# A hand-ordered eight-core graph network kernel: the order of steps is new from the second sample's first layer on

## The chip, the cores and the metric

The kernel runs on the 8 cores of one Trainium2 chip. Every core runs the same program on its own four of the 32 samples; nothing is exchanged between cores. The metric is the device time in microseconds (us) of the slowest core, and the median of several executions is quoted.

## The reference, cut to what matters

Four layers work on x (32 samples of 256 nodes by 512 features), each on the normalised and rectified x, and each adds its result to x. The adjacency adj is 256 x 256.

```python
h = relu(layernorm(x)); x = x + L0(h)    # attention over the 512 columns, weights wq, wk, adj
h = relu(layernorm(x)); x = x + L1(h)    # two kernels over the 256 nodes, below
h = relu(layernorm(x)); x = x + (adj*adj applied to h) + bias
h = relu(layernorm(x)); x = x + L3(h)    # as L1, other weights

# L1 and L3
z_l, z_g, v = h @ W_lang.T, h @ W_grav.T, h @ W_V.T
A_l = relu(cosine(z_l, z_l)) * not_eye
A_g = exp(-squared_distance(z_g) / (2 sigma^2)) * not_eye
K = w * row_normalised(A_l * adj) + (1 - w) * row_normalised(A_g * adj)
out = (K @ v) @ W_O.T
```

## The kernel before, in words

A core works on its four samples in two pairs: samples a and b first, then A and B, which reuse the buffers of a and b. Each sample passes layers 0 to 3. TensorE works in half precision on a high and a low part of every operand, so a product is three matmuls, and after most products ScalarE writes the high part and VectorE the low part.

The program is cut into steps, and a table called ORDER (lines 42 to 94) lists for each engine and for the queue of loads which steps it issues and in which order. `run` (line 461) walks this list. Nothing else sets the order: every engine is in order, so a step that waits holds everything listed behind it on its engine.

A step's name is the sample, the layer, the step and a number. a1G0 is the first half of the grav projection of sample a in layer 1. The steps that are spoken of:

- T turns the normalised x; G and L are the projections with W_grav and W_lang (line 663, 24 matmuls a half); GG and GL are the two Gram matrices (lines 683 to 691); TG and TL add the turned halves (line 707); RL turns the inverse norms (line 717); V are quarters of the product with V and O (line 736); KT turns K (line 746); Y applies K (line 549); S is layer 2 (line 549, 12 matmuls of 512 columns).
- QA, AH, QK, AT and OT are layer 0 on TensorE: the q and k columns, adj times h, the rows of k, the four attention tiles and the turning of the result.
- On VectorE, BS and ST are the statistics of the layer norm, H the low part of h (line 1072 in layer 0, line 1077 in layer 2), RW, RL, BG and K build the kernel K from the Gram matrices (lines 1184 to 1220), E the exponentials, Y and S the additions to x. UV on ScalarE is the exponentials ahead of attention (lines 890 to 894). AB on GpSimd adds the bias of layer 2 (line 1409).
- W steps belong to the weights. The layer-3 weights are late: they come in tiles of 128 x 512 through two buffers, once for their largest value (LX, then MX on VectorE, line 1274) and once more for the split into high and low (LS, then HI on ScalarE, line 1031, and LO on VectorE, line 1333). A load waits until the tile two loads ahead is used. W5 is lang3, W6 grav3 and W4 vo3, the product of V and O, which is first stored to DRAM (VO) and read back.
- The late scale chain: MX steps give one maximum a tile, W3MF (line 1293) reduces them, W3BC in the load queue writes 1.5 KB to DRAM, waits for it, and reads it back broadcast to all partitions (lines 519 to 525), and W3SC on VectorE (lines 1306 to 1309) waits for those rows and makes the scale. Every LS load and every HI step of the late weights waits for that scale. W3FA (lines 1343 to 1359) makes the factors of layer 3 from it.

Of the kernel before, what the change touches and what calls it, by code (L numbers as in the profile page):

```python
# [41 lines left out]
ORDER = {  # L42
    "load": """
        W0M0 W0A W1M0 a0X b0X W0M1 W1M1 W2M0 W2M1 W3M0 W3M1 W4M0 W4M1 W5M0 W5M1 W5LX0 W5LX1 W5LX2 W5LX3 W6LX0
        A0X W6LX1 W4VO0 W4VO1 W6LX2 W6LX3 B0X W4LX0 W4LX1 W4LX2 W4LX3 W3BC W5LS0 W5LS1 W5LS2 W0B W5LS3 W6LS0
# [4 lines left out]
        b0OT a1L0 a1L1 a1GG b1T a1GL a1TG a1V0 a1TL a1RL a1V1 b1G0 a1KT a1V2 a1V3 b1G1 a1Y0 a1Y1 b1L0 b1L1  # L50
        b1GG b1GL b1TG b1V0 b1TL b1RL A0QA A0AH0 a2S A0AH1 b1V1 b1KT b1V2 b1V3 A0QK b1Y0 b1Y1 B0QA B0AH0 B0AH1
        a3T a3G0 a3G1 b2S B0QK a3L0 a3L1 a3GG b3T a3GL b3G0 b3G1 a3TG a3V0 a3TL a3RL a3V1 b3L0 b3L1 a3KT a3V2
        a3V3 b3GG b3GL a3Y0 a3Y1 b3TG b3V0 A0AT0 b3TL b3RL A0AT1 A0AT2 A0AT3 b3V1 A0OT b3KT b3V2 b3V3 b3Y0
        b3Y1 A1T B0AT0 B0AT1 B0AT2 B0AT3 A1G0 B0OT A1G1 A1L0 A1L1 A1GG A1GL B1T A1TG A1V0 A1TL A1RL B1G0 B1G1
        A1V1 A1KT A1V2 A1V3 B1L0 A1Y0 A1Y1 B1L1 B1GG B1GL B1TG B1V0 B1TL B1RL A2S B1V1 B1KT B1V2 B1V3 B1Y0 A3T
        B1Y1 A3G0 A3G1 A3L0 B2S A3L1 A3GG A3GL B3T A3TG A3V0 A3TL B3G0 A3RL B3G1 B3L0 B3L1 B3GG B3GL A3V1 B3TG
        B3V0 B3TL B3RL B3V1 A3KT A3V2 A3V3 B3KT B3V2 B3V3 A3Y0 A3Y1 B3Y0 B3Y1""",
    "act": """
        W0C W0AD a0H0 a0N0 a0H1 a0N1 a0QK W0EX a0AH0 a0AH1 W3CO0 W3CO1 a0UV W1HI0 W1HI1 W3CO2 W3CO3 a0EV0
        a0EV1 W2HI0 a0EH0 a0EV2 a0EH1 a0EV3 a0EH2 b0H0 a0EH3 b0N0 W2HI1 W3HI0 W3HI1 W4CO0 b0H1 b0N1 a0OM0  # L60
        W4CO1 a0OM1 a0AT0 a0AT1 W4CO2 W0SH W4CO3 b0QK a1N0 b0AH0 a1N1 b0AH1 a1T0 a1T1 b0UV b0EV0 b0EV1 b0EH0
        b0EV2 b0EH1 b0EV3 b0EH2 b0EH3 a1G0 b0OM0 b0OM1 a1G1 b0AT0 b0AT1 A0H0 a1L0 A0N0 A0H1 A0N1 a1L1 b1N0
        b1N1 b1T0 b1T1 a1CG a1CL a1EG a1KL a1V0 B0H0 B0N0 B0H1 a1KT b1G0 a1V1 b1G1 b1L0 a2H0 a2N0 b1L1 W5HI0
        b1CG b1CL W5HI1 a2H1 a2N1 A0QK b1EG W5HI2 b1KL A0AH0 W5HI3 A0AH1 b1V0 b1KT b1V1 W6HI0 B0N1 W6HI1 A0UV
        B0QK W6HI2 a3N0 a3N1 W6HI3 a3T0 a3T1 B0AH0 b2H0 b2N0 b2H1 W4HI0 B0AH1 A0EV0 a3G0 A0EV1 b2N1 W4HI1 a3G1
        a3L0 b3N0 b3N1 a3L1 B0UV b3T0 b3T1 W4HI2 W4HI3 a3CG A0EH0 A0EV2 A0EH1 a3CL b3G0 A0EV3 b3G1 A0EH2 a3EG
        b3L0 a3KL A0EH3 a3V0 B0EV0 b3L1 a3KT a3V1 b3CG b3CL B0EV1 B0EH0 B0EV2 B0EH1 a3ST b3EG b3KL A0OM0 A0OM1
        b3V0 A0AT0 A0AT1 B0EV3 b3KT b3V1 A1N0 A1N1 A1T0 A1T1 B0EH2 B0EH3 B0OM0 B0OM1 b3ST B0AT0 B0AT1 A1G0
        A1G1 A1L0 B1N0 B1N1 A1L1 A1CG A1CL B1T0 B1T1 B1G0 A1EG A1KL B1G1 A1V0 A1KT A1V1 B1L0 B1L1 A2H0 A2N0
        B1CG B1CL A2H1 A2N1 B1EG B1KL B1V0 B1KT B1V1 A3N0 A3N1 A3T0 A3T1 A3G0 B2H0 B2N0 B2H1 B2N1 A3G1 A3L0  # L70
        A3L1 B3N0 B3N1 A3CG A3CL B3T0 B3T1 A3EG A3KL B3G0 B3G1 B3L0 B3L1 B3CG B3CL A3V0 B3EG B3KL B3V0 A3KT
        A3V1 B3KT B3V1 A3ST B3ST""",
    "dve": """
        W0MF W0SC a0BS0 a0BS1 a0ST W0AD b0BS0 b0BS1 a0H0 a0H1 a0QM W1MX0 W1MX1 a0AH0 a0AH1 W2MX0 W2MX1 W1MF
        a0Q W3MX0 W1SC W1LO0 W1LO1 W3MX1 a0E0 b0ST a0E1 W2MF a0E2 a0E3 W2LO0 W2SC a0E4 b0H0 W5MX0 W2LO1 a0RS
        a0OM0 W3LO0 a0OM1 W5MX1 W5MX2 a0X0 a0X1 b0H1 a1BS0 a1BS1 a1ST W3LO1 W5MX3 A0BS0 b0QM A0BS1 b0AH0 b0AH1
        A0ST b0Q a1T0 a1T1 W1FA b0E0 b0E1 b0E2 b0E3 W6MX0 b0E4 W6MX1 b0RS b0OM0 b0OM1 a1G0 W6MX2 b0X0 b1BS0
        b0X1 b1BS1 a1G1 b1ST a1L0 a1L1 B0BS0 B0BS1 B0ST a1DG W6MX3 W4MX0 a1DL b1T0 b1T1 a1RW a1RL a1BG a1K
        W4MX1 a1V0 W4MX2 a1KT a1V1 W4MX3 W3MF B0H0 A0H0 A0H1 a1Y0 a1Y1 a2BS0 a2BS1 a2ST W3SC b1G0 b1G1 b1L0
        b1L1 b1DG W5LO0 b1DL W5LO1 b1RW b1RL b1BG A0QM a2H0 a2H1 W5LO2 a2S0 a2S1 a3BS0 b1K a3BS1 W5LO3 A0AH0  # L80
        b1V0 A0AH1 b1KT b1V1 W6LO0 A0Q W6LO1 B0H1 a3ST b1Y0 b1Y1 b2BS0 b2BS1 b2ST W6LO2 W6LO3 a3T0 a3T1 W4LO0
        B0QM B0AH0 b2H0 b2H1 B0AH1 b2S0 b2S1 A0E0 b3BS0 b3BS1 b3ST a3G0 B0Q a3G1 W4LO1 a3L0 a3L1 W3FA a3DG
        b3T0 b3T1 A0E1 W4LO2 W4LO3 a3DL A0E2 a3RW a3RL a3BG A0E3 a3K a3V0 b3G0 b3G1 b3L0 b3L1 B0E0 a3KT a3V1
        b3DG b3DL a3Y0 a3Y1 B0E1 b3RW A0E4 b3RL b3BG A0RS A0OM0 A0OM1 b3K b3V0 A0X0 A0X1 A1BS0 A1BS1 b3KT b3V1
        A1ST B0E2 b3Y0 b3Y1 B0E3 B0E4 B0RS A1T0 A1T1 B0OM0 B0OM1 B0X0 B0X1 B1BS0 B1BS1 B1ST A1G0 A1G1 A1L0
        A1L1 A1DG A1DL B1T0 B1T1 A1RW A1RL A1BG A1K A1V0 A1KT A1V1 B1G0 B1G1 B1L0 A1Y0 A1Y1 A2BS0 A2BS1 A2ST
        B1L1 B1DG B1DL A2H0 A2H1 B1RW B1RL B1BG A2S0 B1K A2S1 A3BS0 A3BS1 A3ST B1V0 B1KT B1V1 A3T0 A3T1 B1Y0
        B1Y1 B2BS0 B2BS1 B2ST B2H0 A3G0 B2H1 A3G1 A3L0 B2S0 B2S1 B3BS0 B3BS1 B3ST A3L1 A3DG A3DL B3T0 B3T1
        A3RW A3RL A3BG B3G0 B3G1 B3L0 B3L1 B3DG B3DL A3K A3V0 B3RW B3RL B3BG B3K A3KT A3V1 B3V0 B3KT B3V1 A3Y0
        A3Y1 B3Y0 B3Y1""",  # L90
# [1379 lines left out]
```

How the kernel before makes its waits and increments, by code:

```python
    def link(self, eng, ins, slot, sample):  # L118
        self.n[slot] += 1
        ins.then_inc(self[slot], 1)
        eng.wait_ge(self[slot], self.at(sample, self.n[slot]))
# [350 lines left out]
            def load(s, j, layer, n):  # L472
                if later(j):
                    sp.wait_ge(x1_done[s], x1_done.at(j, 0))
                sp.dma_start(xin[s][:], x_dram[2 * j + s]).then_inc(xin_landed[s], 16)
# [11 lines left out]
            def load_bias(s, j, layer, n):  # L488
                sp.wait_ge(c_landed, 16)
                sp.dma_start(bias_row[:], bias2.partition_broadcast(P)).then_inc(c_landed, 16)
# [7 lines left out]
                def step(s, j, k, part):  # L499
                    name = MATS[k + 1]
                    n = LATE_LOADS.index(of_matrix(kind, name, part))
                    if n > 1:
                        last = LATE_LOADS[n - 2]
                        m, p = MATS[int(last[1]) + 1], int(last[-1])
                        if last[2:4] == "LX" and kind == "LS":
                            sp.wait_ge(scaled, LATE_SET + 1)
                        elif last[2:4] == "LX":
                            sp.wait_ge(*max_of(of_matrix("MX", m, p)))
                        else:
                            sp.wait_ge(*low_of(m, p))
                    if name == "vo3":
                        sp.wait_ge(vo3_stored, 16 * 2)
                    sp.dma_start(late_tile[n % 2][:], late_matrices[name][part * P:(part + 1) * P, :]).then_inc(
                        late_landed[n % 2], 16)
```

## Time and profile before

| | |
|---|---|
| device time, 3 runs | median 316.38 us (315.51 to 329.82) |
| the profiled execution | 317.4 us |
| its spans, first to last instruction | 315.6 us on core 0, the slowest; 311.6 us on core 2, the shortest; medians of the dies 313.8 and 314.1 us |
| busy on core 0 | TensorE 286.6 us (91%), VectorE 228.7 (72%), ScalarE 162.6 (52%), GpSimd 40.9 (13%) |
| mean granted TensorE clock | 0.983 on core 0, 0.978 to 0.989 over the cores |

The profiled execution took 317.4 us for a span of 315.6 us, so 1.8 us lie around the span. A view of the trace gives the start and length of instructions in us from the span's start; idle time ahead of one stands in brackets with what ended it. The clock is a share of full speed: 1.00 is 2.4 GHz, and a stretch wholly at 1.2 GHz reads 0.50.

### The profile page before, as it was taken

What the parts mean: (1) busy time and instruction counts of PE and PEld (TensorE: products, weight loads), DVE (VectorE), ACT (ScalarE), POOL (GpSimd) and SP (SyncE); (2) the same over time, 40 slices, a digit from 0 to 9 for tenths busy, and PEclk for the clock granted to TensorE, in tenths of its full rate; (3) what the DMA queues carried; (4) which work ended last, traced back from release to release, by engine and by line L of the source; (5) the groups of instructions that cost most, each with busy time, mean ns of one, the idle gap of its engine ahead of it and who ended that gap; (6) DMA issues with size and microseconds to landing.
All of it is one profiled execution on the core that took longest, in us unless ns stands there. A gap on an engine that the chain in (4) does not pass through costs nothing.

```text
span 315.6 us, 5406 instructions; the slowest of 8 cores (311.6 to 315.6 us)
## 1 busy us (share of the span) xinstructions
PE 286.6 (91%) x2079; PEld 206.4 (65%) x2079; DVE 228.7 (72%) x624; ACT 162.6 (52%) x288; POOL 40.9 (13%) x61
## 2 busy tenths in 40 slices
...
GB/s 145 302 331 252 4 33 135 167 35 126 74 35 9 84 98 36 34 101 69 33 3 2 0 69 1 0 69 0 2 0 2 2 0 2 0 3 0 2 0 133
DMA packets 10377, 18.89 MB, mean 60 GB/s; under 512 B 1136, under 2 KB 1520, under 8 KB 10352
## 3 DMA queue, kind: packets, MB, share of 16 engines
...
## 4 chain that ended last, share of the span: by engine, by line
PE 59%; DVE 15%; issue 8%; DMA 7%; ACT 6%; POOL 3%; SPq 1%; DVEq 0%; ACTq 0%; POOLq 0%
PE bank_b L663 11%; PE bank_a L663 7%; PE bank_a L736 7%; PE bank_b L813 6%; PE bank_a L549 5%; DMA zz_a<-o 4%; PE bank_b L736 4%; PE bank_b L549 2%; DVE stats_a L1053 2%; DMA xin_b<-x 1%; POOL rstd_a L1381 1%; DVE stats_b L1053 1%; PE bank_a L707 1%; PE bank_b L609 1%; PE bank_a L609 1%
## 5 line engine op out<-in xcount | busy, mean ns | idle before, releaser
L663 PE MATMUL bank_a<-hT_a,w_grav_h 128*128 128x256 f16 x128 | 21.8, 273 | 0.7 <-ACT hT_a L933 0.7
L942 ACT ACTIVATE zz_b<-bank_b 128x512 f16<-128x512 f32 x16 | 9.4, 594 | 25.1 <-PE bank_b L663 25.1
L663 PE MATMUL bank_b<-hT_b,w_grav_h 128*128 128x256 f16 x128 | 21.9, 273 | 0.1
L663 PE MATMUL bank_a<-hT_a,w_lang_h 128*128 128x256 f16 x128 | 21.8, 273 | 0.0
L663 PE MATMUL bank_b<-hT_b,w_lang_h 128*128 128x256 f16 x128 | 21.8, 273 | 0.0
L736 PE MATMUL bank_b<-w_vo_h,hT_b 128*128 128x512 f16 x64 | 21.0, 379 | 0.0
L736 PE MATMUL bank_a<-w_vo_h,hT_a 128*128 128x512 f16 x64 | 21.0, 379 | 0.0
L1381 POOL TENSOR_TENSOR rstd_a<-var_in_a,minus_half 128x2 f32<-128x2 f32 x8 | 6.9, 867 | 101.2 <-DVE var_in_a L1064 101.2
L942 ACT ACTIVATE zz_a<-bank_a 128x512 f16<-128x512 f32 x16 | 9.4, 592 | 16.3 <-PE bank_a L663 16.3
L1381 POOL TENSOR_TENSOR rstd_b<-var_in_b,minus_half 128x2 f32<-128x2 f32 x8 | 6.7, 832 | 72.6 <-DVE var_in_b L1064 72.6
L663 PE MATMUL bank_a<-hT_a,w_lang_l 128*128 128x256 f16 x64 | 14.4, 273 | 0.0
L663 PE MATMUL bank_a<-hT_a,w_grav_l 128*128 128x256 f16 x64 | 14.4, 273 | 0.0
L663 PE MATMUL bank_b<-hT_b,w_lang_l 128*128 128x256 f16 x64 | 14.4, 273 | 0.0
L663 PE MATMUL bank_b<-hT_b,w_grav_l 128*128 128x256 f16 x64 | 14.4, 272 | 0.0
L813 PE MATMUL bank_b<-E_b 128*128 128x512 f32 x32 | 14.3, 596 | 0.0
L663 PEld LDWEIGHTS bank_a<-hT_a,w_grav_h 128*128 128x128 f16 x128 | 12.5, 98 | 2.5 <-issue 0.9
L663 PEld LDWEIGHTS bank_b<-hT_b,w_grav_h 128*128 128x128 f16 x128 | 12.5, 98 | 2.0 <-issue 0.4
L663 PEld LDWEIGHTS bank_b<-hT_b,w_lang_h 128*128 128x128 f16 x128 | 12.5, 98 | 1.9
L549 PE MATMUL bank_b<-vh_b,zz_b 128*128 128x512 f16 x32 | 10.2, 380 | 3.8 <-DVE zz_b L1227 3.8
L663 PEld LDWEIGHTS bank_a<-hT_a,w_lang_h 128*128 128x128 f16 x128 | 12.5, 98 | 1.5
L1147 DVE SCALAR_TENSOR_TENSOR zz_b<-bank_b,zz_b 128x512 f16<-128x512 f32 x16 | 11.0, 686 | 3.5 <-ACT zz_b L942 3.5
L1147 DVE SCALAR_TENSOR_TENSOR zz_a<-bank_a,zz_a 128x512 f16<-128x512 f32 x16 | 11.0, 685 | 2.7 <-ACT zz_a L942 2.6
(308 smaller groups left out, 802.1 us busy)
## 6 DMA issues: line engine op xcount, KB each, us to landing
late_tile<-lang SPq DMA_DIRECT2D x8, 256.0 KB, 3.0
late_tile<-grav SPq DMA_DIRECT2D x8, 256.0 KB, 2.8
late_tile<-late_vo SPq DMA_DIRECT2D x8, 256.0 KB, 3.0
...
```

Source lines behind the costliest of these rows:

```text
L549: mm = pe.matmul(to, left(a, t), right(b, t), start=start and n == 0, stop=stop and n == len(sums) - 1, skip_group_check=shared)
L609: pe.matmul(bank[s][mt][:, 0:C + 1], left, PT[s][0][:, nt, 0:C + 1], start=nt == 0, stop=False)
L663: mm = pe.matmul(to, w[a][:, dt, et * P:(et + 1) * P], hT[s][part][:, dt, :], start=part == 0 and b == 0 and e == 0 and n == 0, stop=part ...
L707: mm = pe.matmul(to[:, nt * C + mt * P:nt * C + (mt + 1) * P], half[s][:, mt, nt * P:(nt + 1) * P], ident[:], is_transpose=True, start=Fal ...
L736: mm = pe.matmul(bank[s][1 + half][:], hT[s][a][:, dt, half * P:(half + 1) * P], w[b][:, dt, :], start=dt == 0 and a == b, stop=dt == DT - ...
L813: mm = pe.matmul(bank[1][product_bank(tile)][:], staging[wv][kt // 2][:, kt % 2, dt * P:(dt + 1) * P], staging[wo][kt // 2][:, kt % 2, :], ...
L942: act.activation(z[s][0][:, 2 * half:2 * half + 2, :], bank[s][b0 + half][:], ACT.Copy, scale=1.0 / H_SCALE).then_inc(zh_done[s], 1)
L1053: a = dve.bn_stats(stats[s][:, f, ct, :], (xin if f else xs)[s][:, ct, :])
L1147: dve.scalar_tensor_tensor(z[s][1][:, 2 * half:2 * half + 2, :], bank[s][b0 + half][:], 1.0 / H_SCALE, z[s][0][:, 2 * half:2 * half + 2, : ...
L1381: pool.tensor_tensor(rstd[s][:, f, :], var_in[s][:, f, :], minus_half[:], ALU.pow).then_inc(done[s], 1)
```

## The change

Only ORDER is changed. All five lists (load, pe, act, dve, pool) have the same steps as before in another order, from about b0OT, the end of sample b's layer 0, on. No step's code, buffer, semaphore or shape differs. One line of the table, as the diff shows it:

```diff
-        A0X W6LX1 W4VO0 W4VO1 W6LX2 W6LX3 B0X W4LX0 W4LX1 W4LX2 W4LX3 W3BC W5LS0 W5LS1 W5LS2 W0B W5LS3 W6LS0
+        A0X W6LX1 W0B W4VO0 W6LX2 W6LX3 W4VO1 W4LX0 W4LX1 W4LX2 W4LX3 B0X W3BC W5LS0 W5LS1 W5LS2 W5LS3 W6LS0
```

On the load queue (SyncE) this moves the following. late_vo is vo3 in DRAM, xin_b<-x is B0X, the input of sample B, and bias_row is W0B.

```order
 L514 DMA late_tile<-grav 128x512
+L491 DMA bias_row<-bias 128x512
 L530 DMA late_vo<-h_b 128x2x512
+L514 DMA late_tile<-grav 128x512 x2
 L530 DMA late_vo<-hT_b 128x2x512
-L514 DMA late_tile<-grav 128x512 x2
+L514 DMA late_tile<-late_vo 128x512 x4
 L476 DMA xin_b<-x 128x2x512
-L514 DMA late_tile<-late_vo 128x512 x4
 L522 DMA late_abs_max<-abs_max 128x3
 L525 DMA late_rows<-late_abs_max 128x384
```

The four loads of vo3 for its maxima now stand ahead of the input of sample B, which waits for sample b's layer 0; the second half of the store stands behind two grav loads, and the bias has moved up.

On VectorE, around the scale chain. Before, abs_max<-part_max is W3MF and scratch<-late_rows the first row of W3SC:

```order
L1274 TENSOR_REDUCE part_max<-late_tile 128x1
L1293 TENSOR_REDUCE abs_max<-part_max 128x3
L1072 SCALAR_TENSOR_TENSOR h_b<-tmp_b,h_b 128x512
L1072 SCALAR_TENSOR_TENSOR h_a<-tmp_a,h_a 128x512 x2
L1241 SCALAR_TENSOR_TENSOR xs_a<-bank_a,v_unscale,xs_a 128x512 x2
L1053 BN_STATS stats_a<-xs_a 128x6 x2
L1061 BN_AGGR mv_a<-stats_a 128x2 x2
L1063 TENSOR_SCALAR minus_mean_a<-mv_a 128x2
L1064 TENSOR_SCALAR var_in_a<-mv_a 128x2
L1306 TENSOR_REDUCE scratch<-late_rows 128x3
```

Now W3MF stands here, right behind a1DG:

```order
L1163 SCALAR_TENSOR_TENSOR diag,dgg_a<-bank_a,ident 128x128 x2
L1167 TENSOR_SCALAR bg_a<-dgg_a,two_c 128x2
L1274 TENSOR_REDUCE part_max<-late_tile 128x1 x2
L1293 TENSOR_REDUCE abs_max<-part_max 128x3
L1175 SCALAR_TENSOR_TENSOR diag,dgl_a<-zz_a,ident 128x128 x2
L1178 TENSOR_SCALAR nrm_a<-dgl_a,norm_floor 128x2
L1072 SCALAR_TENSOR_TENSOR h_a<-tmp_a,h_a 128x512
L1139 SCALAR_TENSOR_TENSOR hT_b<-bank_b,hT_b 128x512 x2
```

and W3SC here, behind all of sample a's K and values, with W3FA behind it:

```order
L1227 SCALAR_TENSOR_TENSOR zz_a<-bank_a,vh_a 128x512
L1072 SCALAR_TENSOR_TENSOR h_a<-tmp_a,h_a 128x512
L1233 TENSOR_TENSOR zz_a<-bank_a,zz_a 128x512
L1227 SCALAR_TENSOR_TENSOR zz_a<-bank_a,vh_a 128x512
L1306 TENSOR_REDUCE scratch<-late_rows 128x3
L1307 TENSOR_SCALAR scratch<-scratch 128x3
L1308 TENSOR_SCALAR inv<-scratch 128x3
L1309 RECIPROCAL scale<-inv 128x3
L1343 TENSOR_SCALAR inv_gates<-small 128x1
```

Between W3MF and W3SC stood 7 rows; now 21 stand between them.

On VectorE, a2H, the low part of sample a's layer-2 input (h_a<-t_ln_a,h_a), against b1RW to b1BG (lines 1184 to 1213). Before:

```order
L1199 SCALAR_TENSOR_TENSOR deg_b<-deg_b,inv_gates,floor_l_b 128x2
L1201 RECIPROCAL rdeg_b<-deg_b 128x2
L1208 SCALAR_TENSOR_TENSOR zz_b,deg_b<-zz_b,adj_off 128x256 x2
L1211 TENSOR_SCALAR deg_b<-deg_b,inv_gates 128x2
L1213 RECIPROCAL rdeg_b<-deg_b 128x2
L1091 TENSOR_REDUCE qm_a<-qk_a 128x1
L1077 SCALAR_TENSOR_TENSOR h_a<-t_ln_a,h_a 128x512 x2
L1333 SCALAR_TENSOR_TENSOR w_lang_l<-late_tile,scale,w_lang_h 128x512
```

Now:

```order
L1333 SCALAR_TENSOR_TENSOR w_lang_l<-late_tile,scale,w_lang_h 128x512 x2
L1175 SCALAR_TENSOR_TENSOR diag,dgl_b<-zz_b,ident 128x128 x2
L1178 TENSOR_SCALAR nrm_b<-dgl_b,norm_floor 128x2
L1077 SCALAR_TENSOR_TENSOR h_a<-t_ln_a,h_a 128x512 x2
L1184 SCALAR_TENSOR_TENSOR floor_l_b<-nrm_b,eps_gate,rsl_b 128x2
L1185 TENSOR_TENSOR zz_b<-adj_off,bank_b 128x512
```

The low part of h now stands ahead of the kernel rows of sample b. TensorE's list changed with it. Before it ran b1RL A0QA A0AH0 a2S A0AH1 b1V1 b1KT b1V2 b1V3 A0QK b1Y0 b1Y1, and now b1RL b1V1 a2S b1KT b1V2 b1V3 A0QA A0AH0 b1Y0 b1Y1, with A0AH1 and A0QK behind a3T.

## Rows read from the trace of the kernel before

**Rows 1.** The waits of TensorE on core 0: us in total, times, longest.

```profile
PE bank_b L683 <- DVE zz_b L1151: 4.8, 1, 4.8
...
PE bank_a L549 <- DVE h_a L1077: 2.6, 1, 2.6
```

**Rows 2.** TensorE's timeline, core 0: start, length, line, operands, idle before.

```profile
80.50 0.39 PE L683 MATMUL bank_a<-zz_a 128*128 128x128 f16 x4
...
82.49 0.66 PE L707 MATMUL bank_a<-ident,zz_a 128*128 128x128 f32 x4 [0.28 <-ACT zz_a L951]
...
107.69 0.61 PE L683 MATMUL bank_b<-zz_b 128*128 128x128 f16 x4 [4.81 <-DVE zz_b L1151]
...
113.77 0.60 PE L707 MATMUL bank_b<-ident,zz_b 128*128 128x128 f32 x4
...
116.63 0.43 PE L717 MATMUL bank_b<-ident,rsl_b 128*128 128x128 f32 x2 [0.53 <-POOL rsl_b L1389]
...
123.35 1.53 PE L549 MATMUL bank_a<-h_a,adj_h 128*128 128x512 f16 x4 [2.65 <-DVE h_a L1077]
...
133.11 0.39 PE L549 MATMUL bank_b<-vh_b,zz_b 128*128 128x512 f16 x1 [0.87 <-DVE zz_b L1227]
...
141.12 0.27 PE L663 MATMUL bank_a<-hT_a,w_grav_h 128*128 128x256 f16 x1 [0.72 <-ACT hT_a L933]
```

**Rows 3.** Windows, core 0: from:to, us, busy (count) by engine, PEclk, DMA, GB/s.

```profile
107.00:114.00 7.00, 6.12 (x35) 4.50 (x36) 4.42 (x14) 1.59 (x4) 0.00 (x0) 0.53 0.24 84
...
123.35:127.37 4.02, 4.02 (x17) 2.43 (x18) 3.72 (x7) 0.00 (x0) 0.00 (x0) 0.58 0.28 69
...
178.00:205.00 27.00, 25.19 (x181) 17.64 (x179) 19.99 (x57) 13.85 (x25) 2.00 (x3) 1.00 0.06 20
```

**Rows 4.** VectorE's timeline around the scale chain, core 0.

```profile
94.67 0.17 DVE L1293 TENSOR_REDUCE abs_max<-part_max 128x3 f32<-128x12 f32 x1 [0.29 <-DVE part_max L1274]
...
105.43 0.66 DVE L1306 TENSOR_REDUCE scratch<-late_rows 128x3 f32<-128x384 f32 x1 [5.03 <-DMA late_rows<-late_abs_max]
...
106.74 0.69 DVE L1147 SCALAR_TENSOR_TENSOR zz_b<-bank_b,zz_b 128x512 f16<-128x512 f32 x1
...
112.01 0.75 DVE L1333 SCALAR_TENSOR_TENSOR w_lang_l<-late_tile,scale,w_lang_h 128x512 f16<-128x512 f32 x1
```

**Rows 5.** The load queue's timeline, core 0: start, length, line, transfer.

```profile
74.97 0.38 SPq L476 DMA_DIRECT2D xin_b<-x  x1
```

**Rows 6.** DMA issues of the page: KB each, median us to landing.

```profile
late_tile<-grav SPq DMA_DIRECT2D x8, 256.0 KB, 2.8
```

**Rows 7.** VectorE's timeline over sample a's K, layer 1, core 0.

```profile
81.73 1.27 DVE L1274 TENSOR_REDUCE part_max<-late_tile 128x1 f32<-128x512 f32 x2
...
85.13 0.22 DVE L1184 SCALAR_TENSOR_TENSOR floor_l_a<-nrm_a,eps_gate,rsl_a 128x2 f32<-128x2 f32 x1 [0.21 <-PE bank_a L717]
...
87.20 0.40 DVE L1208 SCALAR_TENSOR_TENSOR zz_a<-zz_a,adj_off 128x256 f32<-128x256 f32 x1
...
88.46 0.88 DVE L1220 SCALAR_TENSOR_TENSOR zz_a<-zz_a,rdeg_a 128x256 f32<-128x256 f32 x2
```

**Rows 8.** GpSimd's and VectorE's timelines near 119 us, core 0.

```profile
118.29 2.50 POOL L1409 TENSOR_TENSOR xs_a<-xs_a,bias_row 128x512 f32<-128x512 f32 x2 [1.71 <-DMA bias_row<-bias]
...
119.69 1.37 DVE L1208 SCALAR_TENSOR_TENSOR zz_b<-zz_b,adj_off 128x256 f32<-128x256 f32 x1
```

**Rows 9.** ScalarE's timeline over A0UV, its first and last instruction.

```profile
134.28 0.20 ACT L890 ACTIVATE ea_a<-qd_a 128x4 f32<-128x4 f32 x1
...
135.76 1.06 ACT L894 ACTIVATE uv_a<-r_a 128x1024 f32<-128x1024 f32 x1
```

**Rows 10.** The chain that ended last: start, us, what.

```profile
149.66 5.24 PE bank_a L663 x48
...
179.40 2.59 PE bank_a L549 x12
```

**Rows 11.** TensorE's timeline at b3Y0, core 0.

```profile
196.39 0.39 PE L549 MATMUL bank_b<-vh_b,zz_b 128*128 128x512 f16 x1 [1.54 <-DVE zz_b L1227]
```

68 lines of the change are left out of this document (34 added, 34 removed).

## The prediction, made before the change was run

> **What bounds the kernel now.** I read four views, in this order. The busy table gives TensorE 286.6 us of a span of 315.6, so TensorE's list is the spine, and a gain can only come from its idle time or its slow clock. Its waits [rows 1] have two large entries, each of a single wait, 4.8 and 2.6 us, and small ones. TensorE's timeline [rows 2] places both: 4.81 us ahead of sample b's Gram matrix at 107.69, and 2.65 us ahead of layer 2 of sample a at 123.35. The windows [rows 3] show what follows each: a granted clock of 0.53 over 107 to 114 us and of 0.58 over 123.35 to 127.37 us, between its levels of 1.2 and 2.4 GHz, though TensorE was nearly always busy. So each long wait is paid twice.
>
> What ended the first wait is seen on VectorE [rows 4]. It stood idle for 5.03 us at W3SC, until the broadcast rows landed at 105.43, with sample b's low parts (106.74) queued behind. W3MF had run at 94.67, so the two small transfers of W3BC take 105.43 - 94.67 = 10.8 us from W3MF to W3SC, and only 5.7 us of other VectorE work stood between. The second wait has no transfer in it: the low part of h_a is queued on VectorE behind the whole of b1RW to b1BG, which themselves follow the late norms.
>
> **What the idle and slow time is worth.** For equal TensorE work between 102.9 and 141.1 us:
> - wait for the scale: 4.81 us [rows 2];
> - Gram matrices GG and GL of sample b: 113.77 - 107.69 = 6.08 us. Sample a's GL takes 82.49 - 0.28 - 80.50 = 1.71 us, two of them 3.42, so 2.66 us go to slow clock and a small wait;
> - wait for the inverse norms: 0.53;
> - wait for h_a: 2.65; the slow stretch behind it: 4.02 x (1 - 0.58) = 1.69 [rows 3];
> - waits at b1Y0 and a3G0: 0.87 and 0.72.
> The sum is 13.9 us.
>
> **The change, part by part.** I walked the new lists by hand, each step at the length that it has in the trace, each starting when its engine is free and what it waits for is there. Instructions are the same in number, so no work is added or removed; only waits move.
>
> *Load queue and W3MF.* The vo3 loads no longer stand behind B0X, which was issued at 74.97 [rows 5] when sample b's layer 0 was done. A late tile takes 2.8 us to land [rows 6] and each maximum about 0.6 us (1.27 for two [rows 7]). Eight maxima were spread to 94.67. Now the ring of two buffers turns at 68.7, 70.3, 73.2 and 75.7 us, the last pair is reduced at about 79.8 to 81, and W3MF runs at 81.1, 13.6 us earlier. Cost: an added low maximum or norm step of 0.4 us ahead of b0E4 puts the end of b's layer 0 back by 0.4 us, where TensorE has waited anyway and then has sample a's projections. W0B and the later half of the vo3 store are hidden: the bias is wanted by GpSimd some 45 us later, and the store lands near 68, just ahead of the first vo3 load. B0X moves behind the loads, by about a microsecond, and its statistics by 10 us; nobody waits for it.
>
> *W3SC.* With the same 10.8 us the rows land at 81.1 + 10.8 = 91.9. VectorE comes to W3SC at 92.4: it must first do a1RW to a1K (85.13 to 89.3, 4.2 us [rows 7], now from 84.2), B0BS, B0ST and the values of sample a. So the wait of 5.03 us is gone, with 0.5 us to spare. The bounds are 0 and, on a core where the transfers take a microsecond longer, 1 us of wait, which falls on a1Y and b1G. The Trainium skill, "DMA: Bandwidth & Descriptors", section "Anatomy of one DMA — SWDGE (gpsimd) path", puts the fixed cost of one at about 2 us, most of it the receipt from the target; were it so in this queue, the estimate would be a landing near 85 and a margin of 7 us. The trace shows half of 10.8 us, 5.4 each, and the trace decides.
>
> *W3FA* (1.9 us) now stands behind W3SC. It delays b1G0's low part, which TensorE wants only at b1GG (101.5). By my walk b1G1's low part ends at 101.6, b1GL's last one at 103.4 and b1GL at 105.3. Before, GL ended at 113.8. That is 8.5 us: the first two terms (7.5) and about 1 us from sample a, whose norms no longer stand behind B0BS. The 0.53 of the norms stays.
>
> *a2H ahead of b1RW.* a2H's low part ends at 108.1, and TensorE reaches a2S at 109.3: no wait, and no slow stretch. But b1RW starts only at 108.1 and K takes 4.2 us [rows 7], to 112.3; TensorE, with only b1V1 and a2S between b1RL and b1KT, is there at 111.9. Price 0 to 0.5 us. b1Y0 then starts at 117.0, against 133.11 [rows 2]. A0AH1 and A0QK (1.3 + 0.54 us), which stood ahead of it, now come later, so for equal work the lead is 16.1 - 1.8 = 14.3 us.
>
> *Port of GpSimd.* The two bias additions run 2.50 us [rows 8], and under them a step of line 1208 took 1.37 us instead of 0.40 [rows 7]. The second addition of sample a now falls near 107.5 to 109, on a2H and b1RW. I take 0.5 us for it; bounds 0 and 1.5. The Trainium skill, "SBUF — State Buffer", section "SBUF: two separate sides", calls VectorE's and GpSimd's common port an exclusive lock, held for the whole instruction; by that rule the price would be up to one addition, about 1.25 us, ahead of b1KT.
>
> *What is late next.* Scale at 93.7 instead of 106.7 starts the ring of 12 split loads 13 us earlier. Its tiles are wanted by a3G0 (grav3), reached at 128.8 in my walk; the last grav tile is split at 128.2. That is a margin of only 0.6 us. a3G0 also waits for A0UV, since it writes the bank that attention reads. A0QK moved behind A0AH1, which waits for PT and the q copy, so A0UV (136.8 - 134.3 = 2.5 us [rows 9]) ends at 129.9: a new wait of 1.1 us. b2S waits some 0.3 us for its h. A0OT, now right behind A0AT3 instead of behind b3V1, waits for the reciprocals and the scaled output: a new wait of 1 us. At a3Y0 the lead is 179.40 [rows 10] - 165.8 = 13.6 us; after A0OT 12.7 to 13.3 us, as b3V1's place is swapped. The wait at b3Y0 (1.54 us [rows 11]) stays, since the same steps precede it.
>
> *The second pair.* From A1T on the lists differ only by single places (A1V1 before B1G, A3K before B3G0, A3RL before B3G0). TensorE was there without long waits, and each has 4 us of cover (a half of a projection is 2.62 us, from 5.24 for two [rows 10]). I cost it at nothing; if the cover fails it costs 0.5 us each way.
>
> **The sum.** Lead by the walk 13.2 us, less 0.5 for the port, less 0.7 for waits of under half a microsecond that a hand walk passes over: 12 us. The profiled execution has a span of 315.6 and 1.8 us around it: 303.6 + 1.8 = 305.4. It stood 1.0 us above the median of 316.4; from that median it is 304.4. I say **305 us**, 3.6% less. A comparison of this kernel can tell about 2%, 6.3 us, from no change.
>
> **The rivals.**
> - *The ring of late weights ends on the path* (chance 0.13). For: only 0.6 us of margin at a3G0, and HI and LO steps stand between steps that wait for TensorE. Against: the ring needs 2.8 us for a load [rows 6], 0.75 for a low part [rows 4] and about as much for a high one a round, and starts 13 us earlier. Price: one or two rounds' loads bare, 3 to 6 us: 308 to 311.
> - *The scale is still late* (0.08). The maxima of vo3 need the store, which needs two grav loads, which need VectorE. If W3MF comes 6 us later than I have it (87), the rows land near 98, VectorE stands there and holds b1G0: of the 14 us about 6 are lost: 311.
> - *The new waits slow the clock again* (0.06). The two waits of 2.65 and 4.81 us were followed by a clock near 0.55; the 1.54 us wait stands in a window with clock 1.00 [rows 3, 11]. If three new waits of about 1 us each led to a stretch like the one at 123 us, 3 x 1.7 = 5 us: 310. The Trainium skill, "TensorE: Matmul & The Clock Gate", section "Part 1: The HAM clock gate", says that activity releases the throttle, so idle time at any of these places speaks for it; by that rule the same 310.
> - *Slower: every round of the ring is bare* (0.05). The HI and LO steps now stand in ScalarE's and VectorE's lists ahead of a3T, b2H and A0UV. If a tile's load lands after its engine is there, engine and TensorE wait, and the next load is issued later by as much, so the lag adds up over six rounds. Bare at 2.8 to 3.5 us each, 17 to 21 us go against 14: 320 to 323. It decides from 14/6 = 2.4 us a round.
> - The change does what it says, by its lists; that rival has no chance of its own.
>
> **Range and chances.** My forecast has 0.68, its own range 302 to 308 (port, margins and small waits at their bounds). The range takes in the rivals up to 310: **301 to 310**. Faster by over 2% (under 310.0): 0.68, most of the ring's case (0.09), and the lower parts of the next two (0.05): 0.82. Within 2%: 0.13. Slower: 0.05.
>
> **What would show it.** Right: W3MF near 81, no idle time of VectorE at line 1306, TensorE's wait at line 683 of sample b under half a microsecond, no wait at a2S, a clock of 1.00 from 60 us on, and b1Y0 near 117. New short waits at a3G0 (ended by ScalarE's uv or VectorE's split) and at A0OT (line 625, sample a). Wrong: idle time of VectorE ahead of line 1306 or 1333, of ScalarE ahead of line 1031 with a late_tile as what ended it, or a clock under 0.9 in any window there.

## The result, and the profile after

| | before | after |
|---|---|---|
| device time, median | 315.51 us (315.20 to 316.38) | 306.61 us (305.95 to 307.84, 4 runs) |
| ratio, 95% interval | | 0.9717 (0.9669 to 0.9764) |
| profiled execution: time, slowest span | 317.4, 315.6 us | 307.84, 305.7 us |
| TensorE busy on that core | 286.6 us | 283.3 us |

In some executions a few cores run at a lower clock throughout, whatever the kernel: medians and ratios leave these executions out, and rows are of cores that do not. The forecast was 305 us in a range of 301 to 310. The time fell by 8.9 us, 2.8%, against a forecast of 3.6%. The busy time of TensorE fell by 3.3 us with the same instructions, which goes with the clock (0.983 before, 0.994 now on the slowest core); the rest is idle time.

The spans of the cores differ by up to 4.7 us:

```profile
core 1: 305.7 us, clock 0.994
...
core 3: 301.0 us, clock 1.000
```

Most of that is the start: core 1 comes to sample b's layer 0 at 52.42 us and core 3 at 49.32. The other 1.6 us are a slow stretch of core 1 that is shown below. Where no other core is named, rows of after are of core 1, the slowest. Core 0 of before came to sample b's layer 0 at 52.90, so the leads of core 1 over it are read 0.5 us high. VectorE's timeline around the scale chain, with start, length, line and operands, idle time ahead in brackets:

```profile
80.90 0.17 DVE L1293 TENSOR_REDUCE abs_max<-part_max 128x3 f32<-128x12 f32 x1 [0.29 <-DVE part_max L1274]
...
92.02 0.66 DVE L1306 TENSOR_REDUCE scratch<-late_rows 128x3 f32<-128x384 f32 x1
...
123.91 0.75 DVE L1333 SCALAR_TENSOR_TENSOR w_grav_l<-late_tile,scale,w_grav_h 128x512 f16<-128x512 f32 x1 [0.54 <-ACT w_grav_h L1031]
```

The load queue's timeline, and from the view of DMA issues (KB each, us to landing) the same read on core 1 and on core 0, where it was issued at 81.11:

```profile
81.09 0.32 SPq L522 DMA_DIRECT2D late_abs_max<-abs_max  x1
84.48 0.32 SPq L525 DMA_DIRECT2D late_rows<-late_abs_max  x1
93.33 0.81 SPq L514 DMA_DIRECT2D late_tile<-lang  x2
```

```profile
late_rows<-late_abs_max SPq DMA_DIRECT2D x1, 192.0 KB, 5.4
...
late_rows<-late_abs_max SPq DMA_DIRECT2D x1, 192.0 KB, 8.2
```

W3MF stands at 80.90, where it was put by the walk (81.1), against 94.67 in [rows 4]. The chain that kept VectorE idle for 5.03 us there now has no idle time ahead of line 1306 at 92.02. The rows landed at 84.48 + 5.4 = 89.9 on core 1 and at 81.11 + 8.2 = 89.3 on core 0, where W3SC ran at 89.75: margins of 2.1 and 0.4 us. TensorE's timeline:

```profile
104.89 0.62 PE L707 MATMUL bank_b<-ident,zz_b 128*128 128x128 f32 x4
...
107.69 0.43 PE L717 MATMUL bank_b<-ident,rsl_b 128*128 128x128 f32 x2 [0.45 <-POOL rsl_b L1389]
109.25 0.38 PE L549 MATMUL bank_a<-h_a,adj_h 128*128 128x512 f16 x1
...
112.68 0.84 PE L746 MATMUL bank_b<-ident,zz_b 128*128 128x128 f32 x4 [0.67 <-DVE zz_b L1220]
...
117.85 0.38 PE L549 MATMUL bank_b<-vh_b,zz_b 128*128 128x512 f16 x1
...
130.65 1.04 PE L549 MATMUL bank_b<-h_b,adj_h 128*128 128x512 f16 x4 [1.27 <-DVE h_b L1077]
...
178.30 1.07 PE L625 MATMUL bank_a<-ident,tmp_a 128*128 128x128 f32 x8 [0.73 <-DVE tmp_a L1124]
...
185.10 0.39 PE L549 MATMUL bank_b<-vh_b,zz_b 128*128 128x512 f16 x1 [1.41 <-DVE zz_b L1227]
...
241.17 0.83 PE L746 MATMUL bank_b<-ident,zz_b 128*128 128x128 f32 x4 [1.73 <-DVE zz_b L1220]
```

The waits of 4.81 and 2.65 us of [rows 2] are gone: a2S starts at 109.25 with nothing in brackets. In their place stand three that before did not have: 0.67 for K, 1.27 for h_b ahead of b2S and 0.73 for A0OT's input. The wait of 1.73 us, for K of sample B ahead of B1KT, is an old one that grew. Before, core 0:

```profile
252.81 0.83 PE L746 MATMUL bank_b<-ident,zz_b 128*128 128x128 f32 x4 [1.46 <-DVE zz_b L1220]
```

It was 1.45 to 1.46 us on all eight cores of before, with a clock of 1.00 behind it on each. The windows of after (from:to, us, busy by engine, clock, DMA share, GB/s), the first two of core 1 and the last of core 3:

```profile
104.00:114.00 10.00, 8.88 (x52) 4.86 (x51) 9.10 (x28) 5.55 (x11) 3.66 (x3) 1.00 0.15 52
240.00:246.00 6.00, 4.83 (x16) 1.94 (x16) 5.10 (x12) 0.67 (x2) 0.68 (x1) 0.72 0.00 1
...
240.00:246.00 6.00, 4.58 (x27) 2.40 (x25) 2.86 (x9) 2.81 (x5) 0.90 (x2) 1.00 0.00 0
```

The clock near 104 to 114 us is 1.00, against 0.53 in [rows 3]. But behind the wait of 1.73 us it falls to 0.72 on core 1, and stays at 1.00 on core 3 behind a wait of the same 1.73 us. That is 6 x 0.28 = 1.7 us on the slowest core. The starts say the same: from B1KT to B1Y0 core 1 takes 6.52 us (241.17 to 247.69) and core 3 takes 4.84 (238.09 to 242.93).

### The profile page after: what moved, and what is told of

It is laid out like the page before. It is cut to its first block, busy times and chain, and to the rows that moved or that the text cites. A ratio compares the mean times of both kernels' runs of the same rounds, so it can differ in the third digit from the quotient of the medians.

```text
span 305.7 us, 5405 instructions; the slowest of 8 cores (301.0 to 305.7 us)
## 1 busy us (share of the span) xinstructions
PE 283.3 (93%) x2079; PEld 203.9 (67%) x2079; DVE 227.7 (74%) x624; ACT 162.7 (53%) x288; POOL 42.6 (14%) x61
## 4 chain that ended last, share of the span: by engine, by line
PE 53%; DVE 25%; issue 6%; DMA 5%; ACT 5%; POOL 3%; SPq 2%; DVEq 0%; POOLq 0%; ACTq 0%
PE bank_b L663 10%; PE bank_a L663 9%; PE bank_a L736 7%; PE bank_b L736 5%; DMA hT_a<-lang 5%; PE bank_b L549 4%; PE bank_a L549 3%; DVE part_max L1274 3%; PE bank_a L691 2%; DVE stats_a L1053 2%; POOL rstd_a L1381 2%; DVE h_b L1077 1%; SPq L486 1%; PE bank_b L637 1%; PE bank_a L707 1%
## 5 line engine op out<-in xcount | busy, mean ns | idle before, releaser
L736 PE MATMUL bank_b<-w_vo_h,hT_b 128*128 128x512 f16 x64 | 22.2, 399 | 0.0
L1381 POOL TENSOR_TENSOR rstd_a<-var_in_a,minus_half 128x2 f32<-128x2 f32 x8 | 7.8, 976 | 95.4 <-DVE var_in_a L1064 95.4
L736 PE MATMUL bank_b<-w_vo_l,hT_b 128*128 128x512 f16 x32 | 12.9, 402 | 0.0
```

Of the source, the lines that this page charges most:

```text
L736: mm = pe.matmul(bank[s][1 + half][:], hT[s][a][:, dt, half * P:(half + 1) * P], w[b][:, dt, :], start=dt == 0 and a == b, stop=dt == DT - ...
L1381: pool.tensor_tensor(rstd[s][:, f, :], var_in[s][:, f, :], minus_half[:], ALU.pow).then_inc(done[s], 1)
```

## The experiments

The ORDER table is shortened in the diffs. Every ratio is to the kernel before, run on the same chip.

**1. The scale chain alone.** The kernel before with the new load queue, W3MF moved up, and what must move with them; W3SC, a2H and TensorE's whole list are left.

```diff
 dve: ... a1L1
-    B0BS0 B0BS1 B0ST a1DG W6MX3 W4MX0 a1DL ... a1K W4MX1 a1V0 W4MX2 a1KT a1V1 W4MX3 W3MF B0H0 A0H0 A0H1
+    a1DG W4MX2 W4MX3 W3MF a1DL ... a1K B0BS0 B0BS1 B0ST a1V0 a1KT a1V1 A0H0 A0H1 B0H0
 ...
```

> The kernel before, with the scale chain's part of the change alone: its list of loads, the maxima and W3MF moved up on VectorE, and sample B's input statistics moved behind a1K; W3SC stays where it was. My theory (a late scale stalls VectorE, and the slow clock follows the wait): W3MF near 81.5 us, rows there near 91 to 92, no wait of VectorE ahead of line 1306, TensorE's wait of 4.8 us and the slow Gram matrices gone, 7.5 us less, about 308.5 us in device time; the wait for h_a (2.6 us) stays. Rival (the gain is the whole order, and one wait removed turns into the next): under 4 us less.

Measured: 306.46 us (306.17 to 306.70), ratio 0.9714 (0.9692 to 0.9736). Against 315.66 for before on that chip this is 9.2 us. So this part alone is as fast as the whole change (ratio 0.9717), and more than the 7.5 us expected of it. TensorE's timeline of this kernel at a2S and the window around it, core 3:

```profile
114.58 1.04 PE L549 MATMUL bank_a<-h_a,adj_h 128*128 128x512 f16 x4 [1.68 <-DVE h_a L1077]
...
110.00:118.00 8.00, 6.32 (x41) 3.73 (x40) 7.61 (x23) 4.27 (x9) 1.24 (x2) 1.00 0.15 45
...
185.63 0.39 PE L549 MATMUL bank_b<-vh_b,zz_b 128*128 128x512 f16 x1 [1.55 <-DVE zz_b L1227]
```

The wait for h_a is 1.67 to 1.68 us on all cores, where before had 2.07 to 2.82 (2.65 on core 0), and the clock around it is 1.00 instead of 0.58. So once the first wait is gone, 1 us of this wait and the whole slow stretch of 1.69 us, which the prediction had put down to h_a, go with it.

The last line is b3Y0. Its lead over before [rows 11] is 196.39 - 185.63 = 10.8 us, less 0.6 for the core's start (52.28 against 52.90): 10.1. The changed kernel has 10.8 at this place. So the rest of the new order is worth 0.7 us up to b3Y0, and on three cores the slow stretch of the second pair takes it back: in kernel 1 the wait ahead of B1KT is 1.45 to 1.47 us and the clock behind it is 1.00 on every core.

**2. The low part of h alone.** The kernel before, a2H ahead of b1RW on VectorE.

```diff
-    b1DL W5LO1 b1RW b1RL b1BG A0QM a2H0 a2H1 W5LO2
+    b1DL W5LO1 a2H0 a2H1 b1RW b1RL b1BG A0QM W5LO2
```

> The kernel before, with one edit: a2H0 and a2H1 stand ahead of b1RW on VectorE. Theory (h_a's low part was queued behind the kernel rows of sample b): TensorE's wait of 2.6 us at a2S and the slow stretch behind it go, 4.3 us less, about 312 us; the 4.8 us wait for the scale stays. Rival (K of sample b is then as late as h_a was early): TensorE waits at b1KT instead and the time moves by less than 1.5 us.

Measured: 312.57 us (median of 5), against 315.7 for before on that chip; ratio 0.9913 (0.9885 to 0.9941), some 3 us where 4.3 were expected. TensorE's timeline, core 1:

```profile
104.86 0.61 PE L683 MATMUL bank_b<-zz_b 128*128 128x128 f16 x4 [4.94 <-DVE zz_b L1151]
...
122.03 0.83 PE L746 MATMUL bank_b<-ident,zz_b 128*128 128x128 f32 x4 [1.96 <-DVE zz_b L1220]
```

The scale wait stays. The wait for h_a is gone and one of 1.96 us for K stands in its place, with a clock of 1.00 in the window from 120 to 126 us on every core. What the step brings here is the slow stretch and a part of the wait. So the second slow stretch does not hang on the first wait alone: it is gone here too, though the first wait is still there.

**3. Both, without the rest.** Kernel 1 with the edit of kernel 2.

> The kernel before with the earlier late scale chain (as in before_scale, 306.46) and also A's third-step h (a2H0 a2H1) ahead of b's RW, but W3SC left where it was. Theory now: the second part of the change moves a wait and takes none away; TensorE's wait for h_a (1.68 in before_scale) goes, a wait of about 1.5 for VectorE's K ahead of the K transposes of b comes in its place, and the time is 306.5 within 0.5. Rival (the prediction's): the wait for h_a was worth 1.7 of its own and goes, 304.8.

Measured: 307.46 and 310.55 us, ratio 0.9791 (0.9696 to 0.9886), an interval that holds kernel 1's ratio as well; the two executions lie 1 and 4 us above the 306.5 expected, and no more can be told from two. The profiled span of 305.7 us is that of core 7, whose clock fell to 0.87 and 0.84 over 114 to 126 us; the other cores took 303.3 to 304.9. TensorE's timeline, core 1 (the lines of this kernel are one lower):

```profile
117.72 0.83 PE L745 MATMUL bank_b<-ident,zz_b 128*128 128x128 f32 x4 [1.88 <-DVE zz_b L1219]
```

The wait for h_a of 1.68 has become one of 1.88 for K. The single parts had 9.2 and 3 us, and together they have no more than 9.2: once the scale is early, moving a2H only changes which of VectorE's products TensorE waits for.

**4. The scale asked for too early.** The changed kernel with W3SC ahead of a1RW.

```diff
-    b1T0 b1T1 a1RW a1RL a1BG a1K ... a1KT a1V1 W3SC W3FA
+    b1T0 b1T1 W3SC a1RW a1RL a1BG a1K ... a1KT a1V1 W3FA
```

> The changed kernel, with W3SC alone moved up on VectorE to just ahead of a1RW, five steps behind W3MF as before. Theory (the distance in VectorE's list between the maximum and the scale is what hides the two transfers): VectorE reaches it near 83.5 us and stands until the rows land near 90, a wait of 6 to 7 us on sample a's K; TensorE has only a1V1 and b1G0 to go on with and waits 5 us or more, with a slow clock behind: 7 to 9 us more than the changed kernel, about 314 us. Rival (TensorE's list has other work to cover it): under 3 us more.

Measured: 316.91 us, from a single execution, 10 us above the changed kernel where 7 to 9 were expected. VectorE's timeline, then TensorE's, core 1:

```profile
91.60 0.66 DVE L1306 TENSOR_REDUCE scratch<-late_rows 128x3 f32<-128x384 f32 x1 [9.01 <-DMA late_rows<-late_abs_max]
...
96.78 1.12 PE L746 MATMUL bank_a<-ident,zz_a 128*128 128x128 f32 x4 [10.41 <-DVE zz_a L1220]
```

VectorE stands idle for 9.01 us, TensorE for 10.41, and the whole gain is gone. The early W3MF is worth nothing without the work that stands behind it: what counts is the distance. The other half, W3SC moved back with W3MF left in its old place, was not run.

**5. A third small transfer.** The changed kernel with one more store of 1.5 KB to DRAM in the chain (the counts that the later loads wait for move with it).

```diff
                 sp.wait_ge(late_landed[0], 16 * 7)
+                sp.dma_start(extra_dram..., abs_max[:, m0:m0 + 3]).then_inc(late_landed[0], 16)
+                sp.wait_ge(late_landed[0], 16 * 8)
```

> The changed kernel, with one more small transfer (1.5 KB to DRAM) ahead of the two of the scale chain. It takes 3.4 to 5 us. In the changed kernel the rows land 0.4 to 2 us before W3SC, so the theory says that VectorE now waits 2 to 4 us ahead of line 1306, that b1G0 and a1Y behind it have 3 us of cover on TensorE, and that the kernel loses 0 to 3 us, about 308 us. Rival (the ring of late weight loads is the bound): each load later by 3 us, and b2S and a3G0 wait for it: 3 us or more lost, with idle time ended by late_tile.

Measured: 306.81 and 306.85 us, ratio 0.9728 (0.9702 to 0.9755). The third transfer itself took 3.5 to 5.7 us, and VectorE waits 0.84 us on core 2, 0.35 on core 7 and nowhere else, where 2 to 4 us were expected. Core 2, load queue and VectorE (the lines of this kernel are higher by 1 to 3):

```profile
83.60 0.32 SPq L526 DMA_DIRECT2D extra_abs_max<-abs_max  x1
89.28 0.32 SPq L528 DMA_DIRECT2D late_rows<-late_abs_max  x1
```

```profile
92.20 0.69 DVE L1309 TENSOR_REDUCE scratch<-late_rows 128x3 f32<-128x384 f32 x1 [0.84 <-DMA late_rows<-late_abs_max]
```

The added transfer is nearly free because the broadcast read gave back a part or all of what it took. On core 2 the read was issued 5.7 us later and took 2.9 us instead of 5.3, so the rows landed 3.3 us later (92.2 against 83.56 + 5.3 = 88.9); the margin of 2.1 us took most of that. On core 0 they landed at 84.66 + 3.8 = 88.5, no later than in after, where the read took 8.2. So the length of the read is not its own cost alone; what else is in it is left open.

**6. GpSimd's bias, later.** The changed kernel; the addition also waits for both low halves of h.

```diff
                 pool.wait_ge(t_done[s], t_done.at(j, 2 + ct + 1))
+                pool.wait_ge(hl_done[s], hl_done.at(j, 2))
```

> The changed kernel, but GpSimd's addition of the bias (L1409) also waits until VectorE has written both low halves of that sequence's h; same computation, GpSimd alone is delayed. The two theories differ on why h_b's low halves take 2.35 us for two in place of 1.28, and floor_l_b 0.87 in place of 0.22, beside that addition. Port theory (both engines share a path to the SBUF): without the addition beside them the two h_b of the second layer take 1.28 again, the wait of the S product for h_b (1.27 before it) falls to 0.2 to 0.4, and the time falls by 1 to 2 us, to 304.6 to 305.6. Rival (the low halves wait for ScalarE's high half, or for bank_b, and GpSimd is a bystander): they stay at 2.3, the wait stays at 1.2, and the time stays at 306.6 within 0.4. Above 307.5 would mean that the addition itself, later by about 2 us, is what the scale of the S product or b3T waits for.

Measured: 308.08 and 307.56 us, ratio 0.9754 (0.9706 to 0.9801). VectorE's timeline of after at the two low halves of h_b, then here GpSimd's and VectorE's with the addition for sample a (now line 1410), both core 1:

```profile
128.25 2.35 DVE L1077 SCALAR_TENSOR_TENSOR h_b<-t_ln_b,h_b 128x512 f16<-128x512 f32 x2
```

```profile
107.97 2.50 POOL L1410 TENSOR_TENSOR xs_a<-xs_a,bias_row 128x512 f32<-128x512 f32 x2 [0.42 <-DVE h_a L1077]
108.07 1.18 DVE L1184 SCALAR_TENSOR_TENSOR floor_l_b<-nrm_b,eps_gate,rsl_b 128x2 f32<-128x2 f32 x1 [0.27 <-PE bank_b L717]
...
109.95 0.42 DVE L1194 SCALAR_TENSOR_TENSOR zz_b<-bank_b,zz_b 128x256 f32<-128x256 f32 x1
...
128.44 1.29 DVE L1077 SCALAR_TENSOR_TENSOR h_b<-t_ln_b,h_b 128x512 f16<-128x512 f32 x2
```

The bystander theory falls: nothing but GpSimd's time was changed, and h_b takes 1.29 us in place of 2.35. The rows of sample a show how the two share. An instruction of VectorE on two columns, 0.22 us when alone, begins 0.10 us behind the addition and ends at 109.25, when the first of the two additions (1.25 us) ends. Line 1194, which reads one of its inputs from a PSUM bank, takes its usual 0.42 beside the second. The Trainium skill, "SBUF — State Buffer", section "SBUF: two separate sides", calls the shared pair of ports an exclusive lock, which VectorE wants with two SBUF inputs against a GpSimd operation that reads SBUF; these rows agree with it. The time did not fall, as the port theory had expected; it stands 1 us higher, which two executions do not tell from no change: the wait for K grew from 0.67 to 0.98, and waits of 0.43 and 0.50 us came at a3G0 and b3T, where 1.27 had gone. In the second pair the wait for K grew from 1.73 to 2.04, and four of six cores have the slow stretch behind it. Core 0:

```profile
240.00:246.00 6.00, 4.87 (x16) 2.14 (x16) 5.06 (x12) 0.60 (x1) 0.70 (x1) 0.72 0.00 1
```

**7. The bias on 2 of 512 columns.** Most of the bias is left out of the computation.

```diff
-                pool.tensor_tensor(xs[s][:, ct, :], xs[s][:, ct, :], bias_row[:], ALU.add)
+                pool.tensor_tensor(xs[s][:, ct, 0:2], xs[s][:, ct, 0:2], bias_row[:, 0:2], ALU.add)
```

> The changed kernel with GpSimd's addition of the bias done on 2 of the 512 columns: most of the bias is left out. It takes the cover away wholly, and so bounds what the port costs anywhere in the kernel: eight additions of 1.2 to 1.7 us each are gone. Port theory: all h low halves at 0.64 each, floor_l_b back to 0.22, waits of the S product and of the K transposes for VectorE smaller by up to 1 us each, 303.5 to 305.2. Rival (VectorE's slow instructions have another reason): 306.6 within 0.5.

Measured: 302.85 us (302.51 to 303.15), ratio 0.9593 (0.9559 to 0.9626). So GpSimd's eight additions cost 3.8 us of the changed kernel, more than expected. TensorE's wait in the second pair, core 1:

```profile
237.91 0.83 PE L746 MATMUL bank_b<-ident,zz_b 128*128 128x128 f32 x4 [1.08 <-DVE zz_b L1220]
```

It is 1.08 instead of 1.73 us, the wait at b1KT is gone, that at b2S is 0.18, one of 0.42 for uv has come at a3G0, and the clock in the windows from 236 to 246 us is 1.00, on the other cores as well. Counted from the start of sample b's layer 0, b3Y0 comes 0.9 us earlier than in after (median of the cores, 131.8 against 132.7). The rest of the 3.8 us comes in the second pair, 1.7 of it on three cores as the slow stretch that did not come.

**8. A0OT later.** The changed kernel, TensorE's A0OT behind b3V1.

> The changed kernel with TensorE's A0OT (second sample's first layer, transposes of the output) put behind b3V1 instead of ahead of it. A0OT waits 0.73 for tmp_a there. If that wait is the whole cost, 0.7 us goes and the time is 305.9. Rival: the wait for zz_b ahead of b3Y0 (1.41) or the later A0OT takes it back, since VectorE is what both wait for; then 306.6 within 0.3.

Measured: 308.58 and 309.18 us, ratio 0.9787 (0.9739 to 0.9835). The rival's mechanism held and its 306.6 did not: the kernel is some 2 us slower. The wait of 0.73 is gone, the one at b3Y0 grew from 1.41 by 1.15, and the clock fell behind it. Core 1:

```profile
183.55 0.39 PE L549 MATMUL bank_b<-vh_b,zz_b 128*128 128x512 f16 x1 [2.56 <-DVE zz_b L1227]
...
183.00:191.00 8.00, 7.45 (x42) 5.07 (x43) 4.40 (x7) 3.62 (x6) 0.00 (x0) 0.79 0.00 0
```

The window reads 0.79 on six of the eight cores and 1.00 on the other two: 8 x 0.21 = 1.7 us, the same as in the second pair of after. Where two waits of 0.73 and 1.41 us left the clock alone, the one of 2.56 did not.

**9. A version with the waits filled.** Three kernels with one chip: the changed kernel again, then with three places reordered, then with the edit of experiment 6 as well.

```diff
 pe:  ... b1RL b1V1 a2S
-    b1KT b1V2 b1V3 ... A0AT3 A0OT b3V1 b3KT ... A2S B1V1 B1KT B1V2 B1V3
+    b1V2 b1KT b1V3 ... A0AT3 b3V1 A0OT b3KT ... A2S B1V1 B1V2 B1KT B1V3
 act: ... A0OM0 A0OM1
-    A0AT0 A0AT1 b3V0 b3KT
+    b3V0 A0AT0 A0AT1 b3KT
 dve: ... A0OM0 A0OM1
-    A0X0 A0X1 A1BS0 A1BS1 A1ST b3V0 b3KT b3V1 ... B1DL A2H0 A2H1 ... B1V0 A3BS1 B1KT A3ST B1V1
+    b3V0 A0X0 A0X1 A1BS0 A1BS1 A1ST b3V1 b3KT ... A2H0 B1DL A2H1 ... B1V0 A3BS1 A3ST B1V1 B1KT
```

> The changed kernel once more, unaltered, on the chip of the two runs beside it, so that they have a direct neighbour: 306.6 within 0.6.

> The changed kernel with three places reordered (the whole computation). One: on TensorE the third quarter of b's V product ahead of b's K transposes, which fills their wait of 0.67 for VectorE. Two: the same in the second pair, where the wait is 1.73 and on some cores lowers the clock to 0.72, with VectorE's first low half of A's h ahead of B's diagonal of the low Gram (VectorE idles 1.6 there), and the second low half of V ahead of the low K transposes. Three: in the second layer of b and the second sample's attention, V's second quarter ahead of A0OT (which waits 0.73) and VectorE's low halves of V ahead of A's residual and of K's. If TensorE's waits are what is left to gain, 0.7 + 1.5 + 0.8 = 3.0 us go, and the slow stretch with them: 303.0 to 304.0. Rival: each filled wait opens as large a one behind it, since VectorE is busy without a break from the low Gram on in the second pair, as happened with A0OT alone (0.73 became 1.15 more at b3Y0): 306.0 to 306.8.

> values_first, and GpSimd's addition of the bias behind both low halves of h as in bias_after_h. There the port was freed (h_b 1.29 for two in place of 2.35) and the time did not fall, since the K transposes waited 0.3 longer in both pairs, and two new waits of 0.4 and 0.5 came behind it. With the K transposes' waits covered, the theory gives 0.4 to 0.8 less than values_first: 302.5 to 303.5. Rival: the layer norm behind the later addition is on the path and takes all of it: as values_first or above.

Measured, medians and ratios: 307.49 us, 0.9714 (0.9666 to 0.9761); 305.32 us, 0.9662 (0.9600 to 0.9724); 305.05 us, 0.9641 (0.9604 to 0.9677). The reordered kernel is 2.2 us below the changed one, and the last 2.4, outside the spread of its neighbour (306.68 to 307.66, against 304.55 to 305.23 for the last). The expected 3 us were too much, and so were the 0.4 to 0.8 expected of the last edit: TensorE's timeline of values_first, core 0, shows where waits were filled and where they came back:

```profile
116.38 0.39 PE L549 MATMUL bank_b<-vh_b,zz_b 128*128 128x512 f16 x1 [0.82 <-DVE zz_b L1227]
...
182.81 0.39 PE L549 MATMUL bank_b<-vh_b,zz_b 128*128 128x512 f16 x1 [1.42 <-DVE zz_b L1227]
...
238.94 0.83 PE L746 MATMUL bank_b<-ident,zz_b 128*128 128x128 f32 x4 [0.69 <-DVE zz_b L1220]
243.06 0.39 PE L549 MATMUL bank_b<-vh_b,zz_b 128*128 128x512 f16 x1 [2.00 <-DVE zz_b L1227]
```

In the first place the filled 0.67 came back as 0.82 at b1Y0. In the second the 1.73 fell to 0.69, but the next wait rose from 1.42 to 2.00. In the third b3Y0 started at 182.81 instead of 183.68, 0.87 us earlier where 0.8 were expected. A window of 240 to 246 us still has a clock of 0.77 to 0.88 on five of the eight cores. The last kernel is 0.3 us below it, which is within the spread, so that the later bias pays is not shown.

## Why the prediction was right, and where not

*W3MF and the chain.* Right in place and mechanism: 81.1 predicted, 80.90 measured, no idle time at line 1306. From W3MF the rows took 89.9 - 80.9 = 9.0 us on core 1 and 89.3 - 78.6 = 10.7 on core 0, against the 10.8 of the walk, so the margins are 2.1 and 0.4 us, against its 0.5. The next places follow: the second Gram matrix is done and TG starts at 104.89 (105.3 in the walk), a2S at 109.25 (109.3), b1Y0 at 117.85 (117.0).

*The worth of the first wait.* 7.5 us in the step on idle and slow time and 8.5 with what comes from sample a; 9.2 by experiment 1, and 10.1 by the starts at b3Y0. The sum of 13.9 us describes before rightly, but its terms are not independent: the step that failed is the one that put "wait for h_a: 2.65; the slow stretch behind it: 1.69" beside the first wait as terms of their own. With the scale early, the stretch is not there and the wait is 1.68, so of the 4.3 us only 1.7 were left for a2H to gain.

*The low part of h.* The forecast paid 0 to 0.5 us for b1RW behind a2H. It got a wait of 0.67, inside the walk's error. But the whole part, with the new list of TensorE and all else that is new, gains nothing over experiment 1 (306.46 against 306.61 us), 0.7 us up to b3Y0 and nothing that can be told at the end. TensorE's waits of a quarter microsecond or more from 98 us to b3Y0 (that one left out) add up to 0.29 + 0.36 + 1.68 + 0.25 + 0.43 + 0.73 = 3.7 us in kernel 1, core 3, and to 0.45 + 0.45 + 0.67 + 0.40 + 0.27 + 1.27 + 0.73 = 4.2 in after, so what the edit took away came back as other waits.

*The port.* The mis-sized term. 0.5 us was taken for the stretch of the walk, between bounds of 0 and 1.5. By experiment 7 it is 0.9 us there by the starts at b3Y0, and 1.3 by the waits: those at b1KT (0.67) and b2S (1.27 to 0.18) go with the additions and one of 0.42 at a3G0 comes. The addition of b falls on h_b (2.35 instead of 1.29 us). The 3.8 us of the whole experiment is another quantity: it is what all eight additions cost in the changed kernel, not what the change added, since before met the port too (1.37 instead of 0.40 us in [rows 8]). The walk had placed only the addition of sample a. The lock rule of the Trainium skill, "SBUF — State Buffer", section "SBUF: two separate sides", was cited in the prediction and not followed in its sum; these rows, with about 1.1 us more for two low parts of h_b, are nearer to it.

*What is late next.* A0OT waits 0.73 us, predicted 1. The wait of 1.1 us for A0UV at a3G0 did not come, since b2S was 0.97 us later than the walk had it: uv ended at 130.97 us, when TensorE was still in b2S. In experiments 6 and 7, where b2S hardly waits, 0.42 of it shows. The ring of late weights was never on the path: the longest idle time of VectorE ahead of line 1333 in this stretch is 0.54 us, and it is ScalarE that ends it.

*The lead.* 12 us was forecast. At b3Y0 it is 196.39 [rows 11] - 185.10 = 11.3, less 0.5 for the core's start: 10.8. Of the difference of 1.2 the port accounts for 0.4 to 0.8; the rest is not traced. In the medians 8.9 us are left, for the profiled execution of before stood 1.9 us above its median (the prediction had 1.0) and that of after 1.2 above.

*The second pair.* Costed at nothing, this is the other step that failed. The prediction read it as a stretch "without long waits", but before waits 1.46 us ahead of B1KT and 1.41 ahead of B1Y0. In after the first is 1.73 us, and on three of the eight cores of the profiled execution (0, 1 and 6) the clock of the six microseconds from 240 us on is 0.72 to 0.75, at most 1.7 us. A clock under 0.9 was one of the prediction's own signs of being wrong. The rival of the new waits that slow the clock had named the mechanism but the wrong place, and of its 5 us came 1.7. With it the lead at the end is 315.6 - 305.7 = 9.9 us, 9.4 after the start. That the total still fell near the forecast is in part luck: the first wait was worth more than its price, and a2H with the rest of the order less.
